# A graph-transformer layer: the low half of the first feed-forward weight moves from VectorE to GpSimd, with the unrolled opening and closing re-ordered

## The edit

GpSimd gets the subtraction that makes `wf1_lo`, two instructions of 128x1024, and ScalarE first multiplies the raw weight in place by its gain, two instructions of the same size. VectorE's two fused instructions for it go. In the openings and closings of all five engines the order of the other instructions, the `flex` bank that some of them use, and the waits that follow from both are laid out anew; the loop's own instructions keep their order, with one wait added on GpSimd and two exchanged on TensorE. No arithmetic is added or left out otherwise.

```diff
@@ GpSimd
+            def ff1_weight_lo():
+                for c in range(DC):
+                    ins = pool.tensor_tensor(wf1_lo[:, c, :], raw_f1[:, c, :], wf1_hi[:, c, :], ALU.subtract)
+                ins.then_inc(wf1_lo_made, 1)
...
                 pool.wait_ge(att_T_hi, 1)
                 att_lo(0, 0)
+                val_lo_part(1, 0)
+                pool.wait_ge(ff1_gained, 1)
+                ff1_weight_lo()
                 pool.wait_ge(moments[0], 4)
                 inv_std(0, 3)
-                add_bias(0, 2)
-                pool.wait_ge(val_hi, 3)
-                val_lo_part(1, 0)
                 pool.wait_ge(p_hi_ready, 5)
                 p_lo_part(1, 0)
...
-                pool.wait_ge(w_made, 6)
+                pool.wait_ge(w_made, 5)
@@ ScalarE
+            def gain_ff1():
+                for c in range(DC):
+                    ins = act.activation(raw_f1[:, c, :], raw_f1[:, c, :], ACT.Copy, scale=gain_f1[:, c:c + 1])
+                ins.then_inc(ff1_gained, 1)
...
+                act.wait_ge(gains_set, 2)
+                weight_hi(4, wf1_hi, raw_f1, gain_f1)
+                act.wait_ge(att_ready, 2)
+                att_hi(0, 0)
+                act.wait_ge(adj_T, 2)
+                adj_scaled(1, flex[0])
                 act.wait_ge(shift_T, 3)
                 rows_of_shift(1, 0)
-                att_hi(0, 0)
-                act.wait_ge(gains_set, 2)
-                weight_hi(4, wf1_hi, raw_f1, gain_f1)
...
+                act.wait_ge(w_hi_made, 5)
+                gain_ff1()
+                weight_hi(5, wf2_hi, raw_f2, WS)
                 act.wait_ge(att_ready, 4)
                 act.wait_ge(att_lo_pool, 1)
                 act.wait_ge(aT_ready[0], 16)
                 att_hi(0, 1)
...
                 act.wait_ge(qk, 10)
                 qk_hi_part(2, 1, flex[0])
-                weight_hi(5, wf2_hi, raw_f2, WS)
@@ SyncE
                 sp.wait_ge(x_loaded, 32)
+                sp.wait_ge(x_loaded, 48)
+                load_x(3)
                 sp.wait_ge(adj_T, 1)
                 load_adj(1)
-                sp.wait_ge(x_loaded, 48)
-                load_x(3)
...
-                sp.wait_ge(x_loaded, 64)
-                load_x(4)
                 sp.wait_ge(norm_hi_ready[0], 2)
                 sp.wait_ge(val, 2)
                 norm_T(0, 1, 0)
...
                 norm_T(0, 1, 1)
+                sp.wait_ge(x_loaded, 64)
+                load_x(4)
@@ VectorE
                 attended(1, 0)
+                stats(0, 4, 0)
                 weighted(1, 2)
-                weight_lo(4, wf1_hi, wf1_lo, raw_f1, gain_f1)
...
                 dve.wait_ge(qk_hi, 12)
-                qk_lo_part(2, 3, flex[0])
+                qk_lo_part(2, 3, flex[2])
@@ TensorE
+                ff1_piece(0, 0, flex[0])
                 pe.wait_ge(weight_ready, 3)
-                ff1_piece(0, 0, flex[1])
+                ff1_piece(0, 1, flex[1])
```

More of the change, by code:

```diff
@@ L253, in opening @@
                 norm_T(0, 2, 0)
-                sp.wait_ge(x_loaded, 96)
-                load_x(6)
+                sp.wait_ge(x_loaded, 80)
+                load_x(5)
+                sp.wait_ge(adj_T, 2)
                 load_adj(2)
+                norm_T(0, 2, 1)
                 sp.wait_ge(att_T_hi, 1)
@@ L307, in opening @@
                 att_T(2, 0, 1)
+                sp.wait_ge(att_T_hi, 6)
+                sp.nop(nofuse=True)
+                att_T(2, 1, 0)
+                load_adj(4)
                 sp.wait_ge(att_lo_ready, 3)
@@ L429, in closing @@
                 att_T(12, 0, 0)
+                store(10, 0)
+                sp.wait_ge(adj_T, 14)
+                load_adj(14)
                 sp.wait_ge(att_lo_pool, 13)
@@ L461, in closing @@
                 att_T(13, 0, 1)
+                sp.wait_ge(att_T_hi, 28)
+                sp.nop(nofuse=True)
+                att_T(13, 1, 0)
                 sp.wait_ge(att_lo_ready, 14)
@@ L488, in closing @@
                 att_T(14, 0, 1)
+                att_T(14, 0, 0)
+                sp.wait_ge(att_T_hi, 30)
+                sp.nop(nofuse=True)
+                att_T(14, 1, 0)
                 sp.wait_ge(att_lo_ready, 15)
@@ L583, in opening @@
                 inv_std(0, 0)
+                pool.wait_ge(normed[0], 2)
+                pool.wait_ge(small_loaded, 80)
+                add_bias(0, 0)
                 pool.wait_ge(moments[0], 2)
                 inv_std(0, 1)
-                pool.wait_ge(small_loaded, 80)
-                add_bias(0, 0)
+                pool.wait_ge(normed[0], 4)
+                add_bias(0, 1)
+                pool.wait_ge(moments[0], 3)
+                inv_std(0, 2)
                 pool.wait_ge(norm_hi_ready[0], 1)
                 norm_lo(0, 1, 0)
-                pool.wait_ge(moments[0], 3)
-                inv_std(0, 2)
-                add_bias(0, 1)
                 pool.wait_ge(val_hi, 1)
                 val_lo_part(0, 0)
+                pool.wait_ge(norm_hi_ready[0], 3)
+                pool.wait_ge(nT_ready[0][1], 16)
+                norm_lo(0, 2, 0)
+                pool.wait_ge(p_hi_ready, 1)
                 p_lo_part(0, 0)
@@ L697, in opening @@
                 val_lo_part(3, 1)
-                add_bias(1, 2)
+                norm_lo(0, 5, 0)
+                pool.wait_ge(att_T_hi, 7)
+                att_lo(3, 0)
+                pool.wait_ge(p_hi_ready, 16)
+                p_lo_part(3, 3)
+                add_bias(0, 5)
                 pool.wait_ge(h_hi_ready, 17)
                 h_lo_part(2, 0)
-                p_lo_part(3, 3)
-                att_lo(3, 0)
                 pool.wait_ge(h_hi_ready, 18)
@@ L1084, in opening @@
                 rows_of_shift(0, 0)
-                act.wait_ge(offset_ready[0], 3)
-                normalise(0, 2, 0)
+                act.wait_ge(val_sum, 1)
+                val_hi_part(0, 0)
                 act.wait_ge(logit_moved, 1)
                 exp_of(0, 0)
+                act.wait_ge(norm_lo_pool[0], 1)
+                normalise(0, 2, 0)
+                act.wait_ge(normed[0], 5)
+                act.wait_ge(nT_ready[0][0], 16)
+                norm_hi(0, 2, 0)
                 act.wait_ge(logit_moved, 2)
@@ L1157, in opening @@
                 table_of(ACT.Gelu)
+                act.wait_ge(qk, 10)
+                qk_hi_part(2, 1, flex[1])
+                act.wait_ge(qk, 11)
+                qk_hi_part(2, 2, flex[0])
                 act.wait_ge(qk, 12)
-                qk_hi_part(2, 3, flex[0])
+                qk_hi_part(2, 3, flex[2])
                 act.wait_ge(offset_ready[1], 1)
@@ L1168, in opening @@
                 norm_hi_of(1, 0, 1, flex[0])
-                norm_hi(0, 3, 1)
-                adj_scaled(2, flex[1])
+                p_hi_part(1, 2)
                 act.wait_ge(p_ready, 8)
                 adj_weight(2, flex[1])
-                p_hi_part(1, 3)
+                normalise(0, 3, 1)
+                norm_hi(0, 3, 0)
+                act.wait_ge(normed[0], 8)
+                norm_hi(0, 3, 1)
+                act.wait_ge(ff1_done, 1)
+                gelu(0, 0, flex[0])
                 act.wait_ge(att_ready, 6)
                 att_hi(1, 0)
-                act.wait_ge(ff1_done, 1)
-                gelu(0, 0, flex[1])
-                act.wait_ge(gelu_done, 1)
-                h_hi_part(0, 0)
+                p_hi_part(1, 3)
                 act.wait_ge(shift_T, 5)
                 rows_of_shift(2, 0)
-                act.wait_ge(val_sum, 5)
-                val_hi_part(2, 0)
-                act.wait_ge(ff1_done, 2)
-                gelu(0, 1, flex[0])
-                table_of(ACT.Exp)
+                gelu(0, 1, flex[1])
+                act.wait_ge(ff1_done, 3)
+                gelu(0, 2, flex[0])
+                h_hi_part(0, 0)
                 act.wait_ge(gelu_done, 2)
                 h_hi_part(0, 1)
+                act.wait_ge(gelu_done, 3)
+                h_hi_part(0, 2)
+                act.wait_ge(ff1_done, 4)
+                gelu(0, 3, flex[1])
+                table_of(ACT.Exp)
                 act.wait_ge(logit_moved, 9)
@@ L1218, in opening @@
                 att_hi(1, 1)
+                act.wait_ge(shift_T, 6)
+                rows_of_shift(2, 1)
+                act.wait_ge(h_lo_pool, 2)
+                gelu(0, 5, flex[2])
+                act.wait_ge(ff1_done, 7)
+                act.wait_ge(h_lo_pool, 3)
+                gelu(0, 6, flex[0])
+                h_hi_part(0, 4)
+                act.wait_ge(p_ready, 9)
                 p_hi_part(2, 0)
@@ L1300, in opening @@
                 gelu(1, 6, flex[2])
+                act.wait_ge(gelu_done, 14)
+                h_hi_part(1, 5)
+                act.wait_ge(ff1_done, 16)
+                act.wait_ge(h_lo_pool, 12)
+                gelu(1, 7, flex[0])
+                table_of(ACT.Exp)
                 act.wait_ge(gelu_done, 15)
                 h_hi_part(1, 6)
-                act.wait_ge(ff1_done, 16)
-                act.wait_ge(h_lo_pool, 12)
```

(132 more changed lines are left out.)

1563 lines of the change are left out of this document (719 added, 844 removed).

## The computation

```python
normed = layernorm(hidden, g1, b1)
q, k, v = normed @ Wq + bq, normed @ Wk + bk, normed @ Wv + bv      # 8 heads of 32
logits  = q @ k.T / sqrt(32) + (2 * adj - 1)
weights = softmax(logits) * (0.25 + 0.75 * adj)
weights = weights / maximum(weights.sum(-1), 1e-6)
hidden  = hidden + (weights @ v) @ Wo + bo
h2      = layernorm(hidden, g2, b2)
out     = hidden + gelu(h2 @ Wf1 + bf1) @ Wf2 + bf2                   # 1024 wide inside
```

## Baseline

| what | before |
|---|---|
| median of 3 runs (lowest to highest) | 660.38 us (660.0 to 662.46) |
| the profiled execution: its time, and its span | 662.74 us, 660.9 us |
| TensorE busy | 629.9 us, 95% of the span |
| VectorE, ScalarE, GpSimd busy | 501.4, 531.9, 514.6 us (76, 80, 78%) |
| the chain that ended last, by engine | TensorE 44%, GpSimd 22%, issue 13%, DMA 8%, ScalarE 7% |
| TensorE's granted clock, mean | 0.989 |
| a GpSimd subtraction of 128x1024 float32 to float16 (`p_lo`), mean | 2203 ns |
| a ScalarE copy of 128x1024 float32 (`p_hi`), mean | 1050 ns |

### Profiler output for the unedited kernel

One profiled execution on the slowest core, in us unless ns is written; L12 is line 12 of the kernel. 1 busy time (PEld: TensorE's weight loads), 2 busy tenths in 40 slices (PEclk: granted clock), 3 DMA queues, 4 the chain that ended last, 5 costly groups with the idle time before them and its releaser, 6 DMA issues.

```text
span 660.9 us, 19885 instructions
## 1 busy us (share of the span) xinstructions
PE 629.9 (95%) x8228; PEld 443.0 (67%) x8228; DVE 501.4 (76%) x878; ACT 531.9 (80%) x841; POOL 514.6 (78%) x424
## 2 busy tenths in 40 slices
PE   5886799999999999999999999999999999999997
PEld 4654458675767758576776858577676767668665
DVE  5898998678888889788878888777785868777310
ACT  5677889878888889889898888887789697787661
POOL 2475599979888796988879798786798797776943
PEclk9997899999999999999999999999999999999999
DMA  7816141124532432324243233424514214421220
GB/s 197 272 21 96 25 89 44 35 70 50 144 58 74 96 73 54 79 67 83 71 95 79 55 80 76 74 67 82 65 28 82 70 33 83 58 73 34 65 64 33
DMA packets 129340, 49.52 MB, mean 75 GB/s; under 512 B 102016, under 2 KB 129024, under 8 KB 129280
## 3 DMA queue, kind: packets, MB, share of 16 engines
q1 hardware_dynamic: 128464, 47.87, 33.8%
q10 hardware_dynamic: 816, 0.79, 0.4%
HBM read 16.13 MB, written 8.39 MB: 37 GB/s over the span
## 4 chain that ended last, share of the span: by engine, by line
PE 44%; POOL 22%; issue 13%; DMA 8%; ACT 7%; SPq 4%; DVE 3%; POOLq 0%; ACTq 0%; DVEq 0%
PE flex L2033 24%; PE flex L2153 12%; POOL h_lo L579 6%; POOL p_lo L567 5%; DMA hid<-in_x 3%; PE mixed L2033 2%; DMA nT_lo<-n_lo 2%; POOL rstd L548 2%; DMA aT_lo<-a_lo 2%; POOL v_lo L562 2%; POOL hid L557 2%; PE logit L2113 2%; ACT nrm L1005 1%; POOL var_eps L546 1%; POOL minus_mean L545 1%
## 5 line engine op out<-in xcount | busy, mean ns | idle before, releaser
L567 POOL TENSOR_TENSOR p_lo<-p,p_hi 128x1024 f16<-128x1024 f32 x64 | 140.8, 2203 | 57.7 <-ACT p_hi L1040 57.6
L579 POOL TENSOR_TENSOR h_lo<-h,h_hi 128x512 f16<-128x512 f32 x128 | 148.7, 1183 | 38.8 <-ACT h_hi L1050 37.8
L2153 PE MATMUL flex<-wf_hi,h_hi 128*128 128x256 f16 x512 | 139.7, 273 | 1.8 <-POOL h_lo L579 1.8
L2153 PE MATMUL flex<-wf_hi,h_lo 128*128 128x256 f16 x512 | 139.5, 273 | 0.0
L2153 PE MATMUL flex<-wf_lo,h_hi 128*128 128x256 f16 x512 | 139.5, 273 | 0.0
L1046 ACT ACTIVATE h<-flex,bias_folded 128x512 f32<-128x512 f32 x128 | 87.5, 687 | 33.1 <-PE flex L2033 25.7
L2033 PE MATMUL flex<-nT_hi,wf_hi 128*128 128x512 f16 x256 | 97.2, 380 | 2.6 <-DMA nT_lo<-n_lo 1.6
L2033 PE MATMUL flex<-nT_hi,wf_lo 128*128 128x512 f16 x256 | 97.0, 379 | 0.0
L2033 PE MATMUL flex<-nT_lo,wf_hi 128*128 128x512 f16 x256 | 97.0, 379 | 0.0
L3041 DVE TENSOR_TENSOR e<-logit,adjT 128x1024 f32<-128x1024 f32 x64 | 76.7, 1214 | 11.1 <-PE logit L2113 11.1
L3046 DVE TENSOR_TENSOR p<-e,weight 128x1024 f32<-128x1024 f32 x64 | 82.7, 1307 | 2.8 <-ACT e L1037 2.6
(11 more groups left out here) (123 smaller groups left out, 1611.9 us busy)
## 6 DMA issues: line engine op xcount, KB each, us to landing
hid<-in_x SPq DMA_DIRECT2D x16, 512.0 KB, 4.0
out<-hid SPq DMA_DIRECT2D x32, 256.0 KB, 2.5
adj_sb<-in_adj SPq DMA_DIRECT2D x16, 256.0 KB, 3.1
h_hi<-in_L_gnn_Wf SPq DMA_DIRECT2D x1, 1024.0 KB, 9.3
h_lo<-in_L_gnn_Wf SPq DMA_DIRECT2D x1, 1024.0 KB, 11.8
aT_hi<-a_hi SPq DMA_TRANSPOSE x32, 2.4
aT_lo<-a_lo SPq DMA_TRANSPOSE x32, 2.4
nT_hi<-n_hi SPq DMA_TRANSPOSE x30, 3.3
```

The source lines that it names most:

```text
L567: pool.tensor_tensor(p_lo[s][:, :], p32[s][:, :], p_hi[s][:, :], ALU.subtract).then_inc(p_lo_ready, 1)
L579: pool.tensor_tensor(h_lo[:, f, :], h32[:, f % 4, :], h_hi[:, f, :], ALU.subtract).then_inc(h_lo_pool, 1)
L2153: mm = pe.matmul(dst[:, jj * D:(jj + 1) * D], lhs, rhs, start=(f == 0 and n == 0), stop=(f == FC - 1 and n == 2))
```

## Forecast, written ahead of the run

TensorE was taken to bound the kernel from 79 us on. About 3 us and 1 to 2 us from two earlier holes, plus a little from the clock, less about 0.5 us, gave 656 us (650.5 to 661.5 in 8 of 10).

## On the chip

New time over old: 1.0183, so slower.

The changed kernel took 673.52 us (median of 4 executions, 670.41 to 675.46) against 661.02 us of the kernel before (4 executions, 660.0 to 662.46). The ratio is 1.0183, with a 95% interval of 1.0139 to 1.0227: slower by 12.5 us.

The account below looks back on a forecast made before the run.

Parts of the forecast that it names:

- TensorE bounds the kernel from 79 us on: From 79 to 126 us TensorE is busy throughout; with the loop's order unchanged, the opening's gain should carry to the end.
- The new order costs about 0.5 us of small waits: Re-ordered stretches after 79 us: new small waits, about 0.5 us taken off the expected gain.
- the two holes between 45 and 79 us: Stretches of 45 to 57 and 66 to 79 us, said to hold 10.6 us of idle TensorE.
- Taking the weight's remainder off VectorE and the second weight's split off ScalarE's late stretch: Second hole, 66 to 79 us: moving 2.47 and 1.80 us of work should remove about 3 of 4.6 idle us.
- GpSimd's 4.4 us: Price of the moved subtraction by the page's mean, falling into 45 to 57 us.
- Transposes ahead of loads: First hole, 45 to 57 us, SyncE's queue: moving loads behind transposes should gain 1 to 2 us.
- A little from a clock that falls less: TensorE's granted clock, 0.80 and 0.87 in the two holes: falling less should add a little, no size given.
- The rival: Late GpSimd work delays TensorE's mixing and the closing adds a wait: about 664.8 us; any slower end had chance 0.15.

## Review

### Why the prediction was wrong

The forecast was 656 us; the kernel took 673.52. Its steps in turn:

**TensorE bounds the kernel from 79 us on, so whatever the opening gains or loses is carried to the end.** Right in the main, though what was carried was a loss: the changed kernel is 6.32 us late at its first logits, 5.83 us late in the middle of the loop and 7.6 us at the end of the profiled execution. The loop makes nothing up. Ahead of the loop some is made up even after 79 us: with the bias addition and the small steps exchanged in the kernel before, a delay of 2.37 us at 132.7 us was one of 1.09 us in the loop.

**The new order costs about 0.5 us of small waits, all of them after 79 us.** This is the step that failed: the forecast read the two holes between 45 and 79 us and the new instructions, and put the new order of the first 45 us at nothing. The main cause of the measured outcome is that order: with the changed opening and loop and the old closing the kernel took 668.63 us, 7.1 us more than before, and with the old opening and the changed closing 665.24 us, 3.7 us more. In the opening, GpSimd's list puts a bias addition, which waits for loads until 16.5 us, ahead of the small steps that make unit 1's offset from statistics that were there at 12.3 us. ScalarE, which now normalises unit 1 ahead of emptying unit 0's banks, stands for 4.84 us. Behind this lies a second delay: VectorE's folding of the query and key biases, moved to just after 16.3 us, falls together with GpSimd's bias additions, and a scaling of 128x2 takes 2.15 us. It shows once the first is undone, as then two additions follow each other and ScalarE waits 2.99 us for the folded biases. With the first of the two undone the first logits came 2.3 us earlier, with both undone 5.5 us, and the kernel with the changed opening fell from 668.63 to 664.17 us. So 4.5 us of the opening's 7.1 are shown to come from GpSimd's order; the other 2.6 stay open. The rows for this were in the kernel before: its GpSimd made that offset first, at 15.37 us, and added the bias at 16.90 us, when the last row had landed.

In the closing, put at no more than those small waits, the cause is shown for one execution, 675.23 us long, of the changed kernel with two of GpSimd's steps in the opening put back. There the product of the softmax weights and the second normalisation's remainders took 3.09 us and 3.73 us for the pair beside GpSimd's subtractions; TensorE then waited 2.2 us and ran the next 5 us at a granted clock of 0.66. In an execution of 668.83 us with one of the two steps put back and the same closing, the same instructions took 1.22 and 1.50 us, the clock stayed at 1.00, and 3.8 us less were lost behind the last maximum. That the same collisions make the other long executions is not shown. Ten executions of the changed closing fall into two groups some 3.5 us apart, but ten of the kernel before with only the bias addition and the small steps exchanged, whose closing is the old one, fall into two groups as well, 662.35 to 664.49 us at a granted clock of 0.989 to 0.992 and 666.2 to 666.88 us at 0.984 or 0.985. A clock that falls in the opening is a rival that no run separated. What the closing loses in its shorter executions was not isolated.

**Taking the weight's remainder off VectorE and the second weight's split off ScalarE's late stretch fills 3 us of a hole.** Missed. With the weight's new path alone the kernel took 661.35 us against 661.94, ratio 1.0008 (0.9991 to 1.0026). GpSimd's 4.4 us were priced as if they cost only GpSimd's own idle time. In that run, while GpSimd made the remainder (4.65 us), two VectorE instructions that need 0.69 and 1.21 us took 2.09 and 3.14, so 3.3 us went back to the engine that was to be relieved of 2.47. In the changed kernel itself the remainder ran from 56.48 to 60.69 us, mostly beside a VectorE maximum of 2.29 us that was not slowed, so it cost little there. The earlier split of the second weight was not run by itself.

**Transposes ahead of loads give 1 to 2 us.** The row was misread. The issue of 1.23 us on the chain is that of a transpose itself, not of a load; the loads behind it took 0.58 and 0.54 us to issue (SyncE's queue in the kernel before):

```profile
46.69 1.23 SPq L186 DMA_TRANSPOSE nT_hi<-n_hi  x1
47.97 0.58 SPq L177 DMA_DIRECT2D hid<-in_x  x1
48.59 0.54 SPq L181 DMA_DIRECT2D adj_sb<-in_adj  x1
```

In the changed kernel a load of rows and one of the adjacency stand behind the same transpose still (52.10, 53.37 and 54.00 us); the load that moved behind transposes is an earlier one, and those transposes came later than before, the first at 32.29 us and not at 26.55. The queue's order was not run by itself.

**A little from a clock that falls less.** The other way. TensorE's mean granted clock (1.00 is its level of 2.4 GHz, 0.50 that of 1.2 GHz) in two stretches, first of the kernel before, then of the changed one:

```profile
20.00:30.00 10.00, 9.13 (x144) 7.71 (x144) 9.92 (x16) 5.73 (x11) 5.33 (x6) 1.00 0.76 226
20.00:100.00 80.00, 65.55 (x1023) 43.41 (x1024) 72.54 (x117) 63.44 (x97) 52.70 (x44) 0.91 0.41 86
20.00:30.00 10.00, 6.55 (x42) 3.42 (x43) 4.65 (x13) 6.20 (x11) 4.76 (x8) 0.66 0.49 154
20.00:100.00 80.00, 64.94 (x1005) 41.96 (x1006) 68.32 (x112) 63.81 (x98) 55.52 (x45) 0.87 0.34 75
```

(Columns: the stretch and its length, busy time of TensorE, its weight loads, VectorE, ScalarE and GpSimd, the granted clock, DMA share, GB/s.) In the changed kernel the clock fell during the wait of 5.0 us that the late normalisation brings TensorE. How much of the loss it carries is not isolated: with unit 1's small steps put back ahead of the bias addition it was 0.91 over this stretch again, and 4.6 of the 5.8 us in the loop stayed.

**The rival: GpSimd's subtractions come late and hold up the mixing, and the closing adds a wait, 664.8 us.** The right sign, and the cause in part. The remainder was done 6.5 us before the next softmax remainder (67.16 us), so it held nothing up; the closing did lose time, 3.7 us by itself.

The hold of one engine by the other agrees with a page of the Trainium skill. "SBUF — State Buffer", section "Who interferes with whom", says that a VectorE instruction with two SBUF inputs, or in a two-port mode, and a GpSimd instruction that reads SBUF can't run together, and that the one issued first blocks the other for its whole length. By that rule, the trace agrees: `p`, `n_lo`, `a_lo` and the scalings of SBUF operands were held, and an addition out of PSUM (`e`, 1.22 us at 56.81 in the changed kernel) and the maximum (2.29 us), both beside the weight's remainder, were not.

### What to carry to other kernels

An engine with a fixed order stands at the first wait that isn't met, here 6.85 us at one for loads. When a list is re-ordered, check for each moved step when its operand arrives and what small step now lies behind it, first of all in the opening, whose loss the bound loop here carried to the end. A price on GpSimd is to be read beside what VectorE does in those same microseconds: in these traces VectorE work on two SBUF operands, or a scaling of one, stood until the GpSimd instruction ahead of it ended (2.09 us for 0.69, 2.11 for 0.17), while work out of PSUM (1.22 us) and the maximum (2.29 us) passed. And where an order leaves such a pair starting about 0.1 us apart, it can fall either way: several executions are needed, and in the profile the greatest duration of a line beside its median (3184 and 1219 ns for `p` in the changed kernel, 1985 and 1217 in the one before) points to the hold: that greatest `p` stands in the changed closing, at 572.89 us, 0.03 us behind the start of a GpSimd subtraction.

### What the runs showed of the hardware

- A scaling of 128x2 float32 on VectorE took 2.11 us, and one of 128x256 2.44 us, while a GpSimd addition of 128x1024 ran; without it they took 0.17 and 0.29 us.
- The winner of a pair was decided by a start 0.11 or 0.12 us earlier: the VectorE product or the GpSimd subtraction then took 1.22 or 2.13 us, and the loser, the subtraction or the product, 3.10 or 3.09.
- In the loop the hold is regular: a `n_lo` of 2.36 to 2.38 us (median 0.69) in most iterations of every kernel here, the one before included (2.37 us at 270.89, 309.01, 347.13 and 385.25), where TensorE bounds the loop anyway.
- Executions of one kernel go with their mean granted clock: of 19 of the kernel before, the three at 0.992 took 659.4 to 659.81 us and the eight at 0.987 661.95 to 663.28 us. Which of the two brings the other is not shown.
